# Convolution with the inputs as weights in four column groups, in one program block with the feed-forward

## The chip, the cores and the metric

The kernel runs on one core of a Trainium2 chip. The metric is the device time of one execution in microseconds (us). TensorE is the matmul engine (PE in the profile, PEld its weight loads), VectorE is DVE, ScalarE ACT, GpSimd POOL, SyncE SP; here SP does nothing but issue transfers (DMAs).

## The reference, cut to what matters

```python
x = x + attention(paged_attention(x, ...), ...)        # x is [32, 32, 512]
x = x + ffn(conv(x, lengths, ...), ...)

def conv(u, length, ...):                  # u[b, h, l]: 32 sequences, 32 channels, 512 positions
    mask = (arange(512) < length[:, None])
    u_m = u * mask[:, None, :]
    kernel = ...                           # one filter of 512 taps per channel h
    y = irfft(rfft(u_m, 1024) * rfft(kernel, 1024))[..., :512]     # causal convolution along l
    y = y + u_m * D[:, None]
    return y * mask[:, None, :]

def ffn(x, W_base, b_base, W_router, ...):                  # per token (b, h), 512 features
    base_out = x @ W_base.T + b_base
    weights = sparsemax(x @ W_router.T + b_router)          # 8 experts
    h = einsum('bsd,edr->bser', x, lora_A)                  # rank 16
    return base_out + einsum('bser,bse,ero->bso', h, weights, lora_B)
```

Every product is float32. D is folded into tap 0 of the filter.

## The kernel before, in words

The kernel is a row of program blocks; each ends with all engines meeting. Most of the time goes to the projections and the paged attention (up to about 1180 us). The last three blocks matter here.

**`attend_own` (line 1187)** is the second attention, in a loop over 8 tiles of 128 tokens. Token rows are (b, s), s the channel, so a tile holds 4 sequences (BPT) with all 32 channels. VectorE adds the attention's output to the row of `m.x` (`residual`, line 1573) and writes its masked copy `um` (line 1578, semaphore `masked`); TensorE turns `um` (`turn_um`, line 1394), ScalarE copies it into `m.um_t` (line 1487), which holds, for each of 4 blocks of 128 positions, columns in the order (s, b). Early in the block the filters go to DRAM (`m.lag_dram`), and when the last projection is made SP reads the filters of the first 16 channels back (line 1273). `toeplitz` (line 1181) reads one filter with a row step of one element: partition p gets the filter shifted by p, 512 columns, 256 KB. The ring `m.toep` has 16 slots (TOEP).

**`convolve` (line 1607)** makes, for each of 32 channels, four products that add up in one bank (line 1666): the filter's block d, 128x128, is the weights, and the masked inputs of that channel, 128, 96, 64 and 32 columns, stream. Eight banks go round (RING); slots are reused for channels 16 to 31. The result has the positions on partitions, which is what the feed-forward wants. VectorE multiplies it with the mask and writes it into `m.y_t` at column (b, s) (line 1683). SP issues the base weights, the other feed-forward weights (line 1634) and then one filter after each channel (line 1637). ScalarE and GpSimd split the base weights into a high and a low part (lines 1644, 1651).

**`feed_forward` (line 1688)** goes through 8 tiles. ScalarE copies the tile of `m.y_t` (`fetch`, lines 1718 and 1720), GpSimd makes the low part (line 1747). TensorE: `route` (line 1759, 4 products), `base` (lines 1768 to 1770, 12 products of 512 columns, one pass each), `turn` (line 1775), `lora` (line 1779). VectorE: `route_weights` (lines 1808 to 1819, sparsemax), `finish` (lines 1824 and 1827), which adds `m.x`, the bias and the bank. SP writes the tile out (line 1850). The order on each engine is written out: TensorE runs base(i), turn(i), route(i+1), lora(i); VectorE runs route_weights(i+1), finish(i).

A float32 product is recorded as two records of two passes each; a transpose as one record.

Of the kernel before, what the change touches and what calls it, by code (L numbers as in the profile page):

```python
# [15 lines left out]
P = 128  # L16
# [111 lines left out]
def build(nc, t):  # L128

    ctx = ExitStack()  # L130
    with ctx:
# [14 lines left out]
        m.lag_dram = scratch("lag_dram", [S, L + P])  # L146

# [35 lines left out]
        convolve(nc, t, m)  # L183
        feed_forward(nc, t, m)
# [1002 lines left out]
def attend_own(nc, t, m):  # L1187
# [70 lines left out]
    um_turned, um_copied = sem("um_turned"), sem("um_copied")  # L1258
    PARTS = 16 * 4
# [5 lines left out]
    with scope, nc.Block() as block:  # L1265
        @block.sync
        def _(sp):
# [339 lines left out]
def convolve(nc, t, m):  # L1607
# [14 lines left out]
    m.ffn_in = sem("ffn_in")  # L1622
    weights_in, high_ready, low_ready = sem("ffn_weights_in"), sem("ffn_high_ready"), sem("ffn_low_ready")
    convolved, copied, order = sem("convolved"), sem("conv_copied"), sem("vector_order5")
    u_t = m.um_t.rearrange("p k (s b) -> p k s b", b=B)
    y_t = m.y_t.rearrange("p k (b s) -> p k b s", b=B)

    with nc.Block() as block:
        @block.sync
        def _(sp):  # L1630
# [8 lines left out]
        @block.scalar  # L1639
        def _(act):  # L1640
            act.wait_ge(weights_in, 16)
            for piece in range(KT):
                cols = slice(piece * DM, (piece + 1) * DM)
                nc.scalar.activation(exact(m.base_high[:, cols]), raw[:, cols], ACT.Copy).then_inc(high_ready, 1)

        @block.gpsimd
        def _(pool):
            for piece in range(KT):
                cols = slice(piece * DM, (piece + 1) * DM)
                pool.wait_ge(high_ready, piece + 1)  # L1650
                nc.gpsimd.tensor_tensor(exact(m.base_low[:, cols]), raw[:, cols], m.base_high[:, cols], ALU.subtract).then_inc(low_ready, 1)
            pool.wait_ge(low_ready, KT)

        @block.tensor
        def _(pe):
# [16 lines left out]
        @block.vector  # L1672
        def _(dve):
            dve.sem_inc(copied, LEAD)
            link = link_on(dve, order)
# [221 lines left out]
```

## Time and profile before

| | us |
|---|---|
| median of 3 runs | 1441.63 |
| lowest, highest | 1436.58, 1441.97 |
| the profiled execution, its own time | 1438.34 |
| its span in the trace | 1436.6 |
| convolution, TensorE's first to last product | 1362.25 to 1391.2 |
| feed-forward, from there to the end of the span | 45.4 |

The span is what the trace shows; the time of the execution has 1.7 us around it. TensorE is busy 95% of the span, its weight loads 78%, VectorE 66%. All times in the sections below are microseconds from the span's start, durations of single instructions too unless marked ns.

### The profile page before, as it was taken

To read this page: it belongs to the slowest core of one execution; us is meant where nothing else is said; L and a number is where in the kernel's file an instruction comes from. 1 tells how busy PE (TensorE), PEld (TensorE's weight loads), DVE (VectorE), ACT (ScalarE), POOL (GpSimd) and SP (SyncE) were. 2 spreads that over 40 slices of the span, in tenths; PEclk is the share of its full clock that TensorE was granted. 3 is DMA by queue.
4 is the path that set the end of the run, shared out by engine and by line. 5 is a ranking of instruction groups with operands and counts; after the bars stand their busy time and mean duration, and the time that the engine had idled before them with its cause. 6 is when DMAs were issued, how large, how long until landed. Compare 5 with 4: busy or idle time off the path is not lost. (4 is left out here: it accounts for less than half of the span.)

```text
span 1436.6 us, 30566 instructions
## 1 busy us (share of the span) xinstructions
PE 1371.1 (95%) x8311; PEld 1119.4 (78%) x8311; DVE 954.4 (66%) x2588; ACT 819.7 (57%) x2122; POOL 746.3 (52%) x970
## 2 busy tenths in 40 slices
PE   7999999989999999999999999998989998999998
PEld 5778888868788888888888888887878874656696
DVE  4688878857666766667666767666970028888537
ACT  4689989975555656565556666564322234455312
POOL 1277767774555556555555656554756642122022
PEclk9999999989999999999999999999999999999999
DMA  7543433446778788878787878873111150000341
GB/s 227 152 138 112 135 115 110 133 138 203 221 239 243 239 245 241 242 229 249 233 242 234 246 240 246 239 237 87 52 38 51 51 205 3 0 0 0 128 159 58
DMA packets 246426, 228.39 MB, mean 159 GB/s; under 512 B 29201, under 2 KB 209585, under 8 KB 244593
## 3 DMA queue, kind: packets, MB, share of 16 engines
q1 hardware_dynamic: 216080, 134.70, 32.0%
q0 software_dynamic: 30304, 93.20, 21.3%
q8 instruction: 20, 0.33, 0.1%
q14 instruction: 22, 0.17, 0.0%
HBM read 200.44 MB, written 27.34 MB: 159 GB/s over the span
## 5 line engine op out<-in xcount | busy, mean ns | idle before, releaser
L249 POOL DMA_INDIRECT gathered_values<-in_v,idx_now x256 | 260.5, 1017 | 115.2 <-issue 59.9
L860 DVE CUSTOM_DVE_ANT_0 wk<-psum,wk 128x544 f32<-128x544 f32 x256 | 185.5, 725 | 186.0 <-PE psum L772 178.6
L891 ACT ACTIVATE wk<-psum 128x512 f32<-128x512 f32 x256 | 152.9, 597 | 239.8 <-PE psum L778 239.8
L792 PE MATMUL psum<-wk,gathered_values 128*128 128x128 f32 x2048 | 271.2, 275 | 2.7 <-DMA gathered_values<-v_dram 1.4
L792 PEld LDWEIGHTS psum<-wk,gathered_values 128*128 128x128 f32 x2048 | 248.8, 192 | 4.4 <-DMA gathered_values<-v_dram 2.4
L414 POOL TENSOR_SCALAR roped<-raw,wk 128x128 f32<-128x128 f32 x320 | 185.4, 596 | 103.1 <-DVE raw L596 102.7
L885 ACT ACTIVATE wk<-wk,small 128x544 f32<-128x544 f32 x256 | 191.7, 749 | 29.2 <-DVE small L864 5.0
L771 PE MATMUL psum<-gathered_keys,qb 128*128 128x288 f32 x512 | 171.8, 417 | 15.4 <-DMA gathered_keys<-in_kT 7.9
L628 PE MATMUL psum<-w_high,x_high 128*128 128x512 f32 x384 | 157.4, 410 | 9.4 <-DVE w_low L537 9.4
L778 PE MATMUL psum<-ident,wk 128*128 128x128 f32 x1024 | 154.2, 273 | 1.0 <-DVE wk L840 1.0
L772 PE MATMUL psum<-gathered_keys,qb 128*128 128x256 f32 x512 | 153.1, 381 | 0.0
L630 PE MATMUL psum<-w_high,x_low 128*128 128x512 f32 x384 | 151.0, 393 | 0.0
L629 PE MATMUL psum<-w_low,x_high 128*128 128x512 f32 x384 | 150.8, 393 | 0.0
L778 PEld LDWEIGHTS psum<-ident,wk 128*128 128x128 f32 x1024 | 125.1, 141 | 30.8 <-DVE wk L840 7.6
L840 DVE TENSOR_SCALAR wk<-wk,small 128x512 f32<-128x512 f32 x256 | 125.9, 492 | 0.0
L771 PEld LDWEIGHTS psum<-gathered_keys,qb 128*128 128x128 f32 x512 | 83.1, 192 | 53.2 <-issue 52.2
L772 PEld LDWEIGHTS psum<-gathered_keys,qb 128*128 128x128 f32 x512 | 97.9, 191 | 27.2
L998 POOL TENSOR_TENSOR out_low<-big,out_high 128x1024 fp32r<-128x1024 f32 x30 | 74.6, 2488 | 55.0 <-ACT out_high L1153 55.0
L234 POOL COPY idx_now<-idx 128x4 int32 (+1 forms) x64 | 11.8, 184 | 169.6 <-PE psum L798 166.8
L492 ACT ACTIVATE junk<-raw 128x128 f32<-128x128 f32 x320 | 95.2, 299 | 2.5
L628 PEld LDWEIGHTS psum<-w_high,x_high 128*128 128x128 f32 x384 | 72.7, 189 | 22.6 <-issue 7.3
L1020 PE MATMUL psum<-out_high,wo_high 128*128 128x512 f32 x256 | 81.0, 398 | 8.0 <-POOL wo_low L1002 4.1
(255 smaller groups left out, 2564.1 us busy)
## 6 DMA issues: line engine op xcount, KB each, us to landing
gathered_keys<-in_kT SPq DMA_DIRECT2D x1024, 64.0 KB
q_dram<-stage_q SPq DMA_DIRECT2D x64, 256.0 KB, 2.3
qb<-q_dram POOLq DMA_DIRECT2D x64, 256.0 KB
gathered_values<-in_w SPq DMA_DIRECT2D x11, 1024.0 KB, 5.7
wo_raw<-in_wo SPq DMA_DIRECT2D x32, 256.0 KB, 2.6
big<-lag_dram SPq DMA_DIRECT2D x32, 256.0 KB, 5.2
v_dram<-stage_v SPq DMA_DIRECT2D x64, 64.0 KB, 2.1
k_dram<-stage_q SPq DMA_DIRECT2D x16, 256.0 KB, 2.4
```

What stands on the lines that cost most here:

```text
L249: pool.indirect_dma_start(out=value_block(m, half, k), out_offset=None, in_=t["v"].rearrange("a g k n -> (a g k) n"), in_offset=bass.Indir ...
L414: ins = nc.gpsimd.tensor_scalar(roped[:, g, h * P:(h + 1) * P], raw[:, g, h * P:(h + 1) * P], rinv[:, 4 * g + h:4 * g + h + 1], 1.0, ALU.m ...
L628: nc.tensor.matmul(out, exact(x_high[:, tile, xk]), exact(w_high[:, slot, wk_]), start=(k == 0), stop=False)
L629: nc.tensor.matmul(out, exact(x_high[:, tile, xk]), exact(w_low[:, slot, wk_]), start=False, stop=False)
L630: ins = nc.tensor.matmul(out, exact(x_low[:, tile, xk]), exact(w_high[:, slot, wk_]), start=False, stop=(k == KT - 1))
L771: nc.tensor.matmul(scores_bank(j)[:, 0:first], lhs, kg[:, slot, 0:FIRST, h, :], start=True, stop=True)
L772: nc.tensor.matmul(scores_bank(j)[:, first:LA], lhs, kg[:, slot, FIRST:NPP + 1, h, :], start=True, stop=True).then_inc(scored, 1)
L778: ins = nc.tensor.transpose(turned_bank()[:, k * P:(k + 1) * P], probs[:, j % 4, k * P:(k + 1) * P], m.ident)
L792: ins = nc.tensor.matmul(out_bank(j // HALF)[:, r * P:(r + 1) * P], value_block(m, slot, k)[:, r * D:(r + 1) * D], probs_t[:, j % 2, k * P ...
L860: nc.vector.tensor_tensor_reduce(out=masked[:, j % 2, :], in0=scores_bank(j), in1=mask[:, j // HK, :], scale=1.0, scalar=-3.0e38, op0=ALU. ...
L885: nc.scalar.activation(probs[:, j % 4, :], masked[:, j % 2, :], ACT.Exp, bias=bias[:, j % 4:j % 4 + 1], scale=SCALE, accum_out=row_sum[:, ...
L891: nc.scalar.activation(probs_t[:, j % 2, :], turned_bank(), ACT.Copy).then_inc(p_copied, 1)
```

## The change

The two functions become one, `convolve_and_feed`, with one program block.

- In the convolution the masked inputs of one channel (128 positions x 32 sequences) are the weights and the filter streams, 512, 384, 256 and 128 columns. Four channels form a group; each writes its own 32 partitions of the bank. Eight groups; four banks go round. The rows of the result are (s, b), its columns the positions.
- VectorE masks the 128x512 result by position and length into `y_rows` (two buffers), TensorE turns it with four transposes per group, one group behind the products, ScalarE copies it into `m.y_t`. Columns of `m.y_t` are now in the order (s, b), so one group is one tile of the feed-forward.
- `m.x` has rows (b, s). It is therefore written to DRAM in the order (s, b) in `attend_own`, four transfers of 32 rows a tile, and read back (2 MB) in the new block; VectorE waits for it after the routing of tile 0. The output of a tile leaves in four transfers of 32 rows.
- Tile 0 is fetched by ScalarE after group 2 is copied, and its router products stand on TensorE after the eight groups and the turn of group 6, ahead of the turn of group 7.
- The filters of channels 16 to 31 are read four at a time, when a group has used the slots; the other weights of the feed-forward are read behind them and no longer ahead.

```diff
@@ -144,6 +144,7 @@
         m.k_dram = scratch("k_dram", [2, B, D, HALF * S])
         m.v_dram = scratch("v_dram", [2, B, HALF, S, D])
         m.lag_dram = scratch("lag_dram", [S, L + P])
+        m.x_dram = scratch("x_dram", [TILES, P, DM])
...
-        convolve(nc, t, m)
-        feed_forward(nc, t, m)
+        convolve_and_feed(nc, t, m)
...
+            def store_x(tile):
+                sp.wait_ge(masked, tile + 1 + LEAD)
+                for b in range(BPT):
+                    sp.dma_start(m.x_dram[:, :, :].rearrange("t (g b) n -> (t g) b n", b=B)[:, tile * BPT + b, :], m.x[b * S:(b + 1) * S, tile, :]).then_inc(m.x_stored, 16)
+
+            for tile in range(TILES - 2):
+                store_x(tile)
             sp.wait_ge(made, 3 * TILES + LEAD)
             for i in range(TOEP):
                 toeplitz(sp, m, i, i)
+            for tile in range(TILES - 2, TILES):
+                store_x(tile)
...
-def convolve(nc, t, m):
+def convolve_and_feed(nc, t, m):
 
 
     sem = m.sem
-    RING = 8
-    rev = m.wk[:, 0:KT]
-    mask = m.wk[:, 128:128 + KT * B].rearrange("p (k b) -> p k b", k=KT)
-    rev_in = sem("rev_in")
+    OUTS, TURNED = 4, 6
+    lens_i = m.wk[:, 0:1].bitcast(I32)
+    from_column = m.wk[:, 1:2]
+    y_rows = m.wk[:, 128:128 + 2 * DM].rearrange("p (j n) -> p j n", j=2)
...
-            sp.dma_start(rev, t["consts"][:, C_REV:C_REV + KT]).then_inc(rev_in, 16)
-            sp.dma_start(raw, t["w_base"].rearrange("p k n -> p (k n)")).then_inc(weights_in, 16)
-            for dst, src in ((m.w_rl, t["w_rl"]), (m.lora_b, t["lora_b"]), (m.b_base, row_of(t["b_base"], DM)), (m.b_router, row_of(t["b_router"], EXP))):
-                sp.dma_start(dst, src).then_inc(m.ffn_in, 16)
-            for i in range(S - TOEP):
-                sp.wait_ge(convolved, i + 1)
-                toeplitz(sp, m, TOEP + i, i)
...
-            with pe.Fori(0, S // TOEP) as it:
-                for group in range(TOEP // RING):
-                    for d in range(KT):
-                        for i in range(RING):
-                            slot = group * RING + i
-                            s = TOEP * it + slot
-                            if d == 0:
-                                pe.wait_ge(m.toep_in[slot], 16 * it + 16)
-                                pe.wait_ge(copied, s + 1 - RING + LEAD)
-
-                            ins = nc.tensor.matmul(bank(m, i)[:, d * B:KT * B], m.toep[:, slot, L - (d + 1) * P:L - d * P],
-                                                   u_t[:, 0:KT - d, bass.ds(s, 1), :].rearrange("p k o b -> p k (o b)"),
-                                                   start=(d == 0), stop=(d == KT - 1), skip_group_check=True)
-                            if d == KT - 1:
-                                ins.then_inc(convolved, 1)
...
-            with dve.Fori(0, S // RING) as it:
-                for i in range(RING):
-                    s = RING * it + i
-                    dve.wait_ge(convolved, s + 1)
-                    nc.vector.tensor_tensor(y_t[:, :, :, bass.ds(s, 1)].rearrange("p k b o -> p k (b o)"),
-                                            bank(m, i)[:, 0:KT * B].rearrange("p (k b) -> p k b", k=KT), mask, ALU.mult).then_inc(copied, 1)
-            dve.wait_ge(copied, S + LEAD)
...
+        @block.sync
+        def _(sp):
+            for g in range(BPT):
+                sp.dma_start(lens_i[g * B:(g + 1) * B, :], bass.AP(t["lens2"].tensor, 0, [[1, B], [1, 1]])).then_inc(lens_in, 16)
+            sp.dma_start(raw, t["w_base"].rearrange("p k n -> p (k n)")).then_inc(weights_in, 16)
+            for i in range(S - TOEP):
+                sp.wait_ge(convolved, i // BPT + 1)
+                toeplitz(sp, m, TOEP + i, i)
+            for dst, src in ((m.w_rl, t["w_rl"]), (m.lora_b, t["lora_b"]), (m.b_base, row_of(t["b_base"], DM)), (m.b_router, row_of(t["b_router"], EXP))):
+                sp.dma_start(dst, src).then_inc(m.ffn_in, 16)
+            sp.wait_ge(m.x_stored, 16 * TILES * BPT)
+            sp.dma_start(m.x, m.x_dram.rearrange("t p n -> p t n")).then_inc(m.x_back, 16)
+            out_rows = t["out"].rearrange("(b s) n -> s b n", b=B)
+            for s in out_done:
+                sp.sem_inc(s, 16 * BPT)
+            with sp.Fori(0, TILES // 2) as it:
+                for j in range(2):
+                    sp.wait_ge(finished, 2 * it + j + 1 + LEAD)
+                    for g in range(BPT):
+                        sp.dma_start(out_rows[bass.ds((2 * it + j) * BPT + g, 1), :, :].rearrange("o b n -> (o b) n"),
+                                     result[g * B:(g + 1) * B, j, :]).then_inc(out_done[j], 16)
+            for s in out_done:
+                sp.wait_ge(s, 16 * BPT * (TILES // 2) + 16 * BPT)
...
+            def products(q):
+                if q >= OUTS:
+                    pe.wait_ge(rows_masked, q - OUTS + 1)
+                for g in range(BPT):
+                    s = BPT * q + g
+                    pe.wait_ge(m.toep_in[s % TOEP], 16 * (s // TOEP) + 16)
+                for k in range(KT):
+                    for g in range(BPT):
+                        s = BPT * q + g
+                        ins = nc.tensor.matmul(bank(m, q % OUTS)[g * B:(g + 1) * B, 0:L - k * P], u_t[:, k, s, :], m.toep[:, s % TOEP, k * P:L],
+                                               start=(k == 0), stop=(k == KT - 1), skip_group_check=True)
+                ins.then_inc(convolved, 1)
+
+            def turn_rows(q):
+                pe.wait_ge(rows_masked, q + 1)
+                if q >= 2:
+                    pe.wait_ge(rows_copied, q - 1)
+                for k in range(KT):
+                    ins = nc.tensor.transpose(bank(m, TURNED + q % 2)[:, k * P:(k + 1) * P], y_rows[:, q % 2, (KT - 1 - k) * P:(KT - k) * P], m.ident)
+                ins.then_inc(rows_turned, 1)
+
+            for q in range(TILES):
+                products(q)
+                if q >= 1:
+                    turn_rows(q - 1)
...
             route(0, 0)
+            turn_rows(TILES - 1)
+            pe.wait_ge(low_ready, KT)
+            pe.wait_ge(rows_copied, TILES)
...
+            turn_order = link_on(dve, conv_order)
+            dve.wait_ge(lens_in, 16 * BPT)
+            turn_order(nc.vector.tensor_scalar(from_column, lens_i, -1.0, float(L), ALU.mult, ALU.add))
+            for q in range(TILES):
+                dve.wait_ge(convolved, q + 1)
+                if q >= 2:
+                    dve.wait_ge(rows_turned, q - 1)
+                nc.vector.scalar_tensor_tensor(y_rows[:, q % 2, :], m.keys, from_column, bank(m, q % OUTS), ALU.is_ge, ALU.mult).then_inc(rows_masked, 1)
...
-                dve.wait_ge(out_done[j], 16 * it + 16)
+                dve.wait_ge(out_done[j], 16 * BPT * it + 16 * BPT)
...
+            dve.wait_ge(m.x_back, 16)
...
-            for s in out_done:
-                sp.sem_inc(s, 16)
-            with sp.Fori(0, TILES // 2) as it:
-                for j in range(2):
-                    sp.wait_ge(finished, 2 * it + j + 1 + LEAD)
-                    sp.dma_start(t["out"][bass.ds((2 * it + j) * P, P), :], result[:, j, :]).then_inc(out_done[j], 16)
...
+            def copy_rows(q):
+                act.wait_ge(rows_turned, q + 1)
+                nc.scalar.activation(m.y_t[:, :, q * P:(q + 1) * P], bank(m, TURNED + q % 2).rearrange("p (k n) -> p k n", k=KT), ACT.Copy).then_inc(rows_copied, 1)
...
+            for q in range(TILES):
+                copy_rows(q)
+                if q == 2:
+                    act.wait_ge(rows_copied, 1)
+                    fetch(0, 0)
+            act.wait_ge(rows_copied, TILES)
```

## Rows read from the trace of the kernel before

**Rows 1.** The chain that ended last: start, length, what.

```profile
1392.50 0.64 ACT wk L1718
1393.27 2.15 PE psum L1759 x8
...
1399.03 0.93 PE psum L1759 x8
```

**Rows 2.** Timeline of TensorE, tiles 1 and 2: start, length, line, operation, count.

```profile
1400.25 0.80 PE L1768 MATMUL psum<-w_base_high,y_high 128*128 128x512 f32 x1
1400.88 0.40 PE L1769 MATMUL psum<-w_base_low,y_high 128*128 128x512 f32 x1
...
1403.40 0.27 PE L1775 MATMUL psum<-ident,wk 128*128 128x128 f32 x1
...
1404.89 0.79 PE L1768 MATMUL psum<-w_base_high,y_high 128*128 128x512 f32 x1
```

**Rows 3.** By stage: us, busy PE, PEld, DVE, ACT, POOL, clock, DMA share, GB/s.

```profile
1362.20:1391.20 29.00, 28.91 (x256) 28.81 (x256) 7.61 (x32) 2.19 (x4) 4.97 (x4) 1.00 0.66 209
...
1393.20:1396.60 3.40, 3.33 (x11) 3.02 (x12) 1.00 (x3) 1.48 (x3) 2.50 (x2) 0.50 0.00 0
```

**Rows 4.** Line 1666: the convolution's products, ns min/median/max, first and last start.

```profile
L1666 PE MATMUL psum<-big x256: 248/275/372, 1362.3 to 1390.9; 128*128 x128
```

**Rows 5.** Timeline at the start of the convolution.

```profile
1360.89 0.60 ACT L1487 ACTIVATE big<-psum 128x512 f32<-128x512 f32 x1 [6.02 <-PE psum L1394]
...
1362.25 0.37 PE L1666 MATMUL psum<-big 128*128 x1 [1.40 <-DVEq L1674]
```

**Rows 6.** Timeline of the scores and the turn behind them, 32-column and full-width work.

```profile
1340.83 1.93 PE L1360 MATMUL psum<-big 128*32 128x256 f32 x32 [0.65 <-DVE big L1552]
...
1342.69 0.66 PE L1394 MATMUL psum<-ident,big 128*128 128x128 f32 x4
```

**Rows 7.** Timeline around a switch of form and back, TensorE and its weight loads.

```profile
1350.68 1.09 PE L1368 MATMUL psum<-ident,wk 128*128 128x128 f32 x8 [0.96 <-DVE wk L1571]
...
1351.53 0.71 PE L1400 MATMUL psum<-w_qk_high,ct_high 128*128 128x512 f32 x2
...
1352.17 2.06 PE L1380 MATMUL psum<-wk,big 128*64 128x32 f32 x64
...
1354.16 0.30 PEld L1400 LDWEIGHTS psum<-w_qk_high,ct_high 128*128 128x128 f32 x2
```

**Rows 8.** VectorE's mask of tile 5.

```profile
1321.67 0.75 DVE L1578 SCALAR_TENSOR_TENSOR big<-keys,small,big 128x512 f32<-128x512 f32 x1 [0.15 <-DVE big L1576]
```

**Rows 9.** First 16 filter loads of SP; base weights, last us to landing.

```profile
1335.95 8.62 SPq L1184 DMA_DIRECT2D big<-lag_dram  x16
...
big<-in_w_base SPq DMA_DIRECT2D x1, 1024.0 KB, 4.9
```

**Rows 10.** Output: issue steps in ns; two stores, size, us to landing.

```profile
L1850 SPq FUSED_REGOPS  x8: 46/53/66, 1404.3 to 1433.9; - x8
...
L1850 SPq DMA_DIRECT2D out_x<-qb x8: 332/333/351, 1404.4 to 1434.1; - x8
...
out_x<-qb SPq DMA_DIRECT2D x8, 256.0 KB, 2.0
...
v_dram<-stage_v SPq DMA_DIRECT2D x64, 64.0 KB, 2.1
```

**Rows 11.** Busy time in shorter stretches, columns as in rows 3.

```profile
1364.00:1368.00 4.00, 4.00 (x39) 4.00 (x38) 0.00 (x0) 0.92 (x2) 0.21 (x1) 1.00 0.98 389
1370.00:1374.00 4.00, 4.00 (x39) 4.00 (x38) 0.27 (x2) 0.00 (x0) 2.76 (x3) 1.00 1.00 254
1370.00:1383.00 13.00, 13.00 (x120) 13.00 (x118) 2.63 (x12) 0.00 (x0) 2.76 (x3) 1.00 1.01 309
```

**Rows 12.** Timeline of VectorE: the routing of tile 1, first and last step.

```profile
1399.99 0.17 DVE L1808 TENSOR_TENSOR wk<-psum,big 128x8 f32<-128x8 f32 x1 [1.69 <-PE psum L1759]
...
1402.46 0.29 DVE L1819 TENSOR_TENSOR wk<-psum,wk 128x128 f32<-128x128 f32 x1
```

More of the change, by code:

```diff
@@ L1710, in feed_forward @@
     with nc.Block() as block:
-        @block.scalar
-        def _(act):
-            for s in (y_ready, y_high_ready, l_copied):
-                act.sem_inc(s, LEAD)
-            def fetch(tile, j):
-                act.wait_ge(based, tile + 1 - 2 + LEAD)
-                nc.scalar.activation(y_tile[:, j, :].rearrange("p (k n) -> p k n", k=KT), m.y_t[:, :, bass.ds(tile * P, P)],
-                                     ACT.Copy).then_inc(y_ready, 1)
-                nc.scalar.activation(exact(m.y_high[:, j, :].rearrange("p (k n) -> p k n", k=KT)), m.y_t[:, :, bass.ds(tile * P, P)],
-                                     ACT.Copy).then_inc(y_high_ready, 1)
-            def lora(tile, j):
-                act.wait_ge(l_turned, tile + 1 + LEAD)
-                act.wait_ge(summed, tile + 1 - 2 + LEAD)
-                nc.scalar.activation(lora_t[:, j, :], bank(m, 6 + j)[:, 0:P], ACT.Copy).then_inc(l_copied, 1)
-            def iteration(it, last):
-                fetch(2 * it + 1, 1)
-                lora(2 * it, 0)
-                if not last:
-                    fetch(2 * it + 2, 0)
-                lora(2 * it + 1, 1)
-            fetch(0, 0)
-            with act.Fori(0, TILES // 2 - 1) as it:
-                iteration(it, False)
-            iteration(TILES // 2 - 1, True)
@@ L1740, in _ @@
         @block.gpsimd
         def _(pool):
+            for piece in range(KT):
+                cols = slice(piece * DM, (piece + 1) * DM)
+                pool.wait_ge(high_ready, piece + 1)
+                nc.gpsimd.tensor_tensor(exact(m.base_low[:, cols]), raw[:, cols], m.base_high[:, cols], ALU.subtract).then_inc(low_ready, 1)
             pool.sem_inc(y_low_ready, LEAD)
@@ L1841, in _ @@
             iteration(TILES // 2 - 1, True)
[L1843 to L1852 removed]
+        @block.scalar
@@ new lines, in _, with fetch, lora, iteration @@
+        def _(act):
+            def copy_rows(q):
+                act.wait_ge(rows_turned, q + 1)
+                nc.scalar.activation(m.y_t[:, :, q * P:(q + 1) * P], bank(m, TURNED + q % 2).rearrange("p (k n) -> p k n", k=KT), ACT.Copy).then_inc(rows_copied, 1)
+            act.wait_ge(weights_in, 16)
+            for piece in range(KT):
+                cols = slice(piece * DM, (piece + 1) * DM)
+                nc.scalar.activation(exact(m.base_high[:, cols]), raw[:, cols], ACT.Copy).then_inc(high_ready, 1)
+            for s in (y_ready, y_high_ready, l_copied):
+                act.sem_inc(s, LEAD)
+            def fetch(tile, j):
+                act.wait_ge(based, tile + 1 - 2 + LEAD)
+                nc.scalar.activation(y_tile[:, j, :].rearrange("p (k n) -> p k n", k=KT), m.y_t[:, :, bass.ds(tile * P, P)],
+                                     ACT.Copy).then_inc(y_ready, 1)
+                nc.scalar.activation(exact(m.y_high[:, j, :].rearrange("p (k n) -> p k n", k=KT)), m.y_t[:, :, bass.ds(tile * P, P)],
+                                     ACT.Copy).then_inc(y_high_ready, 1)
+            def lora(tile, j):
+                act.wait_ge(l_turned, tile + 1 + LEAD)
+                act.wait_ge(summed, tile + 1 - 2 + LEAD)
+                nc.scalar.activation(lora_t[:, j, :], bank(m, 6 + j)[:, 0:P], ACT.Copy).then_inc(l_copied, 1)
+            def iteration(it, last):
+                fetch(2 * it + 1, 1)
+                lora(2 * it, 0)
+                if not last:
+                    fetch(2 * it + 2, 0)
+                lora(2 * it + 1, 1)
+            for q in range(TILES):
[4 more added lines that the diff above has]
+            act.wait_ge(rows_copied, TILES)
+            with act.Fori(0, TILES // 2 - 1) as it:
+                iteration(it, False)
+            iteration(TILES // 2 - 1, True)
```

39 lines of the change are left out of this document (6 added, 33 removed).

## Prediction

> **What bounds the kernel now.** I read the chain of waits first, since only work on it can change the end. It is nearly all TensorE from 1393.27 us to the last tile [rows 1]: the feed-forward is bound by TensorE, 4.64 us a tile (first base product of tile 1 at 1400.25, of tile 2 at 1404.89 [rows 2]). Then the table by stage: in the convolution, 1362.2 to 1391.2, TensorE and its weight loads are both busy all the time while VectorE has 7.6 us, ScalarE 2.2 and GpSimd 5.0 [rows 3]. The line's own rows tell why: 256 records (two to a product) in 28.9 us are 113 ns each. The 128 products have 80 columns on average, and a two-pass record of 80 columns at 2.4 GHz needs 67 ns; the router's, of 136 columns, takes 0.93/8 = 116. So the stage runs at the pace of full 128x128 weight loads, not of its columns [rows 1, 4]. Last, the seam between the two stages: the products end near 1391.2, ScalarE copies tile 0 at 1392.50 and the router starts at 1393.27; TensorE idled for those 2 us, and its granted clock is 0.50 (1.2 GHz) from 1393.2 to 1396.6, where the eight router records take 2.15 us instead of 0.93 [rows 1, 3].
>
> **Products in column groups.** Both forms multiply the same numbers; after the change the inputs (32 columns of weights) stand in the array and 512, 384, 256 and 128 filter columns stream, four channels side by side. The 16 products of four channels stream 4 x 1280 columns, each four times (two records of two passes): 5120 x 4 / 2.4 GHz = 8.53 us if they run one by one, and a quarter, 2.13 us, if the four column groups run together. The trace has this very form in the attention scores: 16 products of 256 columns, 32 records, take 1.93 us from first start to last end [rows 6]; one by one they would stream 6.83 us, together 1.71 us, plus the 0.18 us by which a record outlasts its stream (0.40 us for one pass of 512 columns, 0.213 [rows 2]). So four at a time is what this engine does, and different data stream into the four groups there as well. I take 2.13 us a group, 8 x 2.13 = 17.07 us.
>
> **Turning the rows back.** New: four full-width transposes a group. Eight take 1.09 us and four 0.66 [rows 6, 7], so 0.107 each, 0.43 a group. They change the array between 32-column and full-width work and back. Into a grouped form: the two full-width products at 1351.53 end 0.71 us later, so the last of them (0.39 long) started at 1351.85 and streamed until 1352.06; the grouped form starts at 1352.17, 0.11 late. Out of it: 64 records at 1352.17 end at 1354.23, the last started 0.22 before, and the next weight load is at 1354.16, about 0.12 after its 27 ns of stream. The first transpose of four costs 0.07 more (0.66 against 0.27 + 3 x 0.107). Sum 0.30 a group; the ends are 0 (all overlapped) and 0.54 (each of the two switches paying the 0.18 us tail in full, and the first weights of each form) [rows 2, 6, 7]. I take 0.30 as these rows are the same kinds of switch. By 1362.35 + 17.07 + 6 x 0.73 the last product ends at 1383.8, and the turn of group 6 at 1384.5. The Trainium skill, page "TensorEngine Tiling (Array Packing)", section "Key Properties", says that changing the tiling mode drains TensorE. With a full drain each time the group would pay the upper end and the sum would be 7 x 0.24 = 1.7 us worse; the rows show the next form 0.11 to 0.12 us behind the stream, before the modelled end of the last record, so less than that.
>
> **Tile 0 beside the last groups, and the seam.** ScalarE fetches tile 0 after group 2, GpSimd splits it; both have little else. The router of tile 0 (0.93) runs at 1384.5 to 1385.4, under it VectorE masks group 7 (0.75 at most [rows 8], from 1384.0), then the last turn (0.43 + 0.17 tail) to 1386.05 and ScalarE's copy (0.60 [rows 5]) to 1386.7. The first base product starts at 1386.75. TensorE idles 0.7 us there; it idled 1.4 us before 1362.25 and was granted 1.00 behind that [rows 3, 5], so I charge no slow clock. Before, at the steady pace, the first base product would start at 1395.9 (second product of tile 1 at 1400.88 [rows 2], less 4.64, less 0.33 that the first takes when it waits for nothing). **Gain 9.15 us.** No barrier is left there; VectorE's mask writes, most of its 7.6 us [rows 3], were off the path and go. The new masks, 8 x 0.75 us, and copies, 8 x 0.60, have 2.86 us a group to run in; ScalarE waits for the base weights (landed 4.9 us after issue [rows 9]) and splits them in 2.19 [rows 3] before its first copy, done near 1371, and the first wait of TensorE on a copy comes at 1372. Cost nothing, unless the weights land 1.5 us later.
>
> **SyncE and the transfers.** In the attention block it stores x in 32 transfers of 64 KB. Tiles 0 to 5 are masked by 1322.4 and its filter loads only start at 1335.95 [rows 8, 9], so they are free; tile 6 goes after the loads, off the path. Tile 7 is masked some 0.75 us (its four transposes) before ScalarE copies it at 1360.89 [rows 5], so at 1360.1; four issues at 0.33 [rows 10] end at 1361.5, as late as ScalarE's last copy (1361.49 [rows 5]): 0.1 us at the block's end. In the new block four tiny loads and the base weights end near 1363.5; the second 16 filter loads now come four at a time behind groups 0 to 3, issued by 1374.5 (16 issues took 8.62 us before, 0.54 each [rows 9]), then four weight loads, then 2 MB of x. In all 1.05 + 4.19 + 0.80 + 2.10 = 8.14 MB from 1364. The engines carried 389 GB/s in 1364 to 1368, 254 in 1370 to 1374 and 309 over 1370 to 1383, at a share of 0.98 to 1.01 [rows 11]. At 309 for the filters, 389 for the rest the sum is 13.6 + 10.1 = 23.7 us, and 1 us to land: filters by 1381.3 (group 7 wants its own at 1381.6), weights by 1383.5 (router: 1384.5), x by 1389. VectorE waits for x ahead of the routing of tile 1, behind which stand finish(0) and TensorE's turn of tile 1. Before, that routing began 4.1 us after the start of the first base product and was ready 0.65 us early (1402.75 against 1403.40 [rows 2, 12]): x is late from 1391.5. Hidden, with 2.5 us to spare; at 254 GB/s throughout it lands at 1397, 5.5 us late; at 389 throughout it is there at 1386. I charge 0.3 us. The Trainium skill, page "DMA: Bandwidth & Descriptors", section "Specifications", gives 358 GB/s as the limit of HBM for a core; by it x would land near 1388, hidden too, though the row of 1364 to 1368 stands above it with 389.
>
> **Output.** Each tile leaves in four transfers of 64 KB instead of one of 256. Between tiles 4 x 0.39 us are hidden under 4.64. At the end the fourth is issued three issues later: 3 x (0.333 + 0.053) = 1.2 us [rows 10]. A 64 KB store lands in 2.1 us and a 256 KB one in 2.0 [rows 10], so none of it comes back. **Loss 1.2 us.**
>
> **Sum.** 9.15 - 0.1 - 0.3 - 1.2 = 7.55, 7.5 us. Against the profiled execution's own 1438.34 us that is 1430.8. This execution is 3.3 us under the median shown (1441.63); the same share, 0.52%, off the median gives **1434.1 us**. About 0.5% (7.2 us) is what a measurement of this kernel can tell from no change, so the forecast stands on that line.
>
> **Rivals.**
> - *Slower: the accumulating groups do not all overlap.* The scores never accumulate and write half a bank at a time; here each group adds onto the same bank while others do. Were only two to run together, a group of channels takes 4.27 us, 17.1 us more in all, net 9.6 slower: 1451. It decides against the change from 0.94 us more a group (7.5/8), a pitch of 3.8 instead of 2.86. Against it stand the 1.93 us [rows 6]. Chance 8%.
> - *The transfers become the bound.* 8.14 MB instead of 6.04 stand in the stage, 2 MB of them ahead of a VectorE wait. At 254 to 280 GB/s x lands at 1394 to 1397, 2.5 to 5.5 us late, or the weights hold up the router, which stands ahead of the last turn: 1437 to 1440. For it speaks the stretch 1370 to 1374, against it 309 and 389 in the wider ones. Chance 20%; with another 5% that it is much worse (weights and x both over 8 us late) and ends slower.
> - *Switches of form are free or the tail is shorter.* Then some 2 us more: 1432. Chance 20%.
> - *The change doesn't do what it says:* the weights of the router arrive after everything else and tile 0 is routed serially, costing 0.93 plus a wait and a slow clock at the start of the base products, some 2 to 4 us: 1437. Chance 5%.
> - My forecast, within 2 us: 42%.
>
> **How the numbers follow.** Faster by over 0.5% takes the free-switch case (0.20) and a bit over half of the forecast (0.24): 0.44. Slower by over 0.5%: the first rival and the bad end of the second, 0.13. Within: the rest, 0.43. The range 1429 to 1442 takes in a gain of 9.5 us with the spread of the runs at its low end, and the transfer-bound cases at its high one; outside stay the two slower cases.
>
> **What would show it.** Right: grouped product records in eight bursts at a pitch near 2.86 us, from 1362.4 to 1384; the first base product near 1386.8 at clock 1.00; VectorE's wait on the x load absent or under 1 us; the base products at 4.64 us a tile; the last store issued 1.2 us later than before relative to the last sum. Wrong: records of 512 columns starting 213 ns apart on average, where 107 are due, means groups run in pairs; a TensorE idle ahead of groups 4 to 7 that ends with a filter load, or a VectorE idle that ends with x, means transfers bound it; a clock of 0.50 behind 1384 means the seam was kept.

## The result, and the profile after

| | before | after |
|---|---|---|
| median of 5 runs, us | 1440.76 | 1431.25 |
| lowest, highest | 1436.26, 1441.97 | 1428.91, 1433.89 |
| ratio of the two, 95% interval | | 0.9942 (0.993 to 0.9955) |
| profiled execution: own time, span | 1438.34, 1436.6 | 1431.25, 1429.5 |
| T0, start of the last turn of the masked inputs | 1360.20 | 1358.53 |
| T0 to the end of the span | 76.40 | 70.97 |

The change gives 0.58%, 7.1 us between the profiles. T0 is the start of the last four transposes in `attend_own`, the last work of TensorE that both kernels share. Of the 7.1 us, 5.43 lie behind T0, and 1.67 lie ahead of it. Over the 13 profiles that hold this edit or a variant of it T0 lies between 1358.5 and 1363.4, on average at 1361.2, later than the 1360.20 of the one profile of before. So nothing shows the 1.67 to be a gain of the edit, and below the stretch from T0 to the end is compared.

Timeline of the kernel after, from the last turn in the attention block to the third group, TensorE and what matters of the others:

```profile
1358.50 1.70 SPq L1276 DMA_DIRECT2D x_dram<-big  x4
1358.53 0.66 PE L1404 MATMUL psum<-ident,big 128*128 128x128 f32 x4 [0.18 <-DVE big L1588]
1359.22 0.60 ACT L1497 ACTIVATE big<-psum 128x512 f32<-128x512 f32 x1 [6.02 <-PE psum L1404]
1360.59 1.71 SPq L1663 DMA_DIRECT2D wk<-in_lens  x4
1361.51 4.51 PE L1712 MATMUL psum<-big 128*32 128x512 f32 x64 [2.33 <-PEq L1266]
1365.22 0.15 DVE L1778 TENSOR_SCALAR wk<-wk 128x1 f32<-128x1 int32 x1 [6.75 <-DMA wk<-in_lens]
1366.22 0.66 PE L1721 MATMUL psum<-ident,wk 128*128 128x128 f32 x4 [0.19 <-DVE wk L1783]
1366.80 2.36 PE L1712 MATMUL psum<-big 128*32 128x512 f32 x32
1369.10 0.66 PE L1721 MATMUL psum<-ident,wk 128*128 128x128 f32 x4
1369.68 2.36 PE L1712 MATMUL psum<-big 128*32 128x512 f32 x32
```

The first product stands 2.98 us behind T0; before it was 2.05, from the same turn to the first row at line 1666 [rows 5]. The idle is 2.33 us where it was 1.40. From there the groups follow at 1369.68 - 1366.80 = 2.88 us. The lengths reach VectorE late, which costs the first turn 0.19.

The same view at the end of the convolution, with the first base products of tiles 0 to 2:

```profile
1382.31 2.36 PE L1712 MATMUL psum<-big 128*32 128x512 f32 x32 [0.98 <-DMA big<-lag_dram]
1385.09 1.09 PE L1734 MATMUL psum<-big,wk 128*128 128x136 f32 x8
1386.02 0.60 PE L1721 MATMUL psum<-ident,wk 128*128 128x128 f32 x4
1386.66 0.60 ACT L1835 ACTIVATE big<-psum 128x512 f32<-128x512 f32 x1 [0.77 <-PE psum L1721]
1387.69 0.49 PE L1743 MATMUL psum<-w_base_high,y_high 128*128 128x512 f32 x1 [1.07 <-ACT big L1835]
1388.02 0.40 PE L1744 MATMUL psum<-w_base_low,y_high 128*128 128x512 f32 x1
1391.78 0.17 DVE L1795 TENSOR_TENSOR wk<-psum,big 128x8 f32<-128x8 f32 x1 [3.19 <-PE psum L1734]
1392.04 0.80 PE L1743 MATMUL psum<-w_base_high,y_high 128*128 128x512 f32 x1
...
1424.96 0.69 DVE L1814 TENSOR_TENSOR qb<-wk,psum 128x512 f32<-128x512 f32 x1 [1.06 <-issue]
```

Group 7 waits 0.98 us for its filters. The router no longer takes 2.15 us, as it did at [rows 1], but 1.09 with its tail, and the base products start 1.67 us behind the last turn. The last sum ends at 1425.65, 3.85 us before the end of the span; before these were 2.69 (1433.22 + 0.69 to 1436.6).

The table by stretch: us, busy PE, PEld, DVE, ACT, POOL, clock, DMA share, GB/s. The first is the first two groups, the second groups 2 to 7, the third the seam:

```profile
1361.50:1366.00 4.50, 4.49 (x64) 2.26 (x64) 0.74 (x2) 0.00 (x0) 0.00 (x0) 1.00 0.27 40
1366.00:1382.30 16.30, 15.13 (x187) 7.42 (x185) 4.57 (x7) 6.58 (x12) 6.25 (x5) 1.00 1.03 370
1384.70:1387.70 3.00, 1.93 (x17) 1.69 (x17) 1.98 (x8) 1.33 (x3) 0.00 (x0) 1.00 0.92 339
```

Weight loads are down to half of the time where they filled the stage [rows 3], the transfers now fill it (1.03), and the clock is 1.00 throughout.

### The profile page after: what moved, and what is told of

Its sections match the earlier page's. It is cut to its first block and busy times, and to the rows that moved or that the text cites. A ratio compares the mean times of both kernels' runs of the same rounds, so it can differ in the third digit from the quotient of the medians.

```text
span 1429.5 us, 30595 instructions
## 1 busy us (share of the span) xinstructions
PE 1365.1 (95%) x8343; PEld 1101.4 (77%) x8343; DVE 953.3 (67%) x2564; ACT 824.2 (58%) x2130; POOL 746.3 (52%) x970
```

## The experiments

All are made from the kernel after. "Idle" is TensorE's ahead of the first product, "first two" the time of the first 64 records.

| run | median, us | T0 | to first product | idle | first two | filter wait | T0 to end |
|---|---|---|---|---|---|---|---|
| after | 1431.25 | 1358.53 | 2.98 | 2.33 | 4.51 | 0.98 | 70.97 |
| changed again | 1436.03 | 1362.95 | 3.01 | 2.36 | 6.20 | none | 71.35 |
| x held | 1434.63 | 1361.51 | 2.99 | 2.33 | 6.21 | none | 71.39 |
| lengths early | 1433.53 | 1360.41 | 2.99 | 2.33 | 6.20 | none | 71.39 |
| base early | 1433.96 | 1362.15 | 3.00 | 2.35 | 6.20 | none | 70.05 |
| x late | 1445.95 | 1363.39 | 2.98 | 2.33 | 6.20 | none | 80.81 |
| steps behind | 1434.35 | 1362.57 | 2.37 | 1.72 | 4.51 | none | 70.03 |
| two blocks | 1435.44 | 1359.24 | 2.37 | 1.72 | 4.51 | none | 74.46 |
| one transfer | 1436.62 | 1359.24 | 2.49 | 1.83 | 4.51 | none | 73.96 |
| bridged | 1432.61 | 1360.30 | 3.21 | 1.16 | 4.51 | 0.94 | 70.90 |
| seams closed | 1432.36 | 1362.56 | 2.02 | 1.36 | 4.51 | none | 66.54 |
| closed and bridged | 1426.92 | 1361.30 | 2.03 | 0.67 | 4.51 | none | 66.30 |

Channel order (below, 1470.16) is not in the table. x held, lengths early, base early, x late, steps behind and channel order have one time each.

**The changed kernel again.** Nothing is edited; the unchanged file beside the kernel before once more.

> The changed kernel once more, unaltered. Counted from the last turn of the masked inputs to the end of the span, the profile of the changed kernel is 5.4 us shorter than that of the kernel before; the other 1.7 us of their difference lie ahead of it, in code that the change leaves alone. Theory (that part is chance): the ratio comes out near 0.996, 5 to 6 us. Rival (the change also makes the paged attention faster, by where its buffers lie in DRAM): 0.994 again, and the turn early again.

Ratio 0.9957 (0.9941 to 0.9974), 1436.03 against 1441.65. The start of its block differs from the profile above, and so does the clock there (timeline, and the table by stretch):

```profile
1362.95 0.66 PE L1404 MATMUL psum<-ident,big 128*128 128x128 f32 x4 [0.18 <-DVE big L1588]
1365.96 6.20 PE L1712 MATMUL psum<-big 128*32 128x512 f32 x64 [2.36 <-PEq L1266]
...
1365.90:1369.40 3.50, 3.44 (x33) 1.87 (x37) 0.15 (x1) 0.00 (x0) 0.00 (x0) 0.63 0.42 110
```

With the same idle of 2.3 us the clock is down behind it, and the first two groups take 1.69 us more. It was so in 6 of the 7 profiles with an idle of 2.3 us, the seventh being the profile after. This is a cost of the change that the profile after doesn't show. The stretch is worth 76.40 - 71.35 = 5.05 us here, and 5.43 there. The turn was not early again (T0 at 1362.95), as the theory wanted.

**Is it the order of the products that makes them overlap?**

```diff
-                for k in range(KT):
-                    for g in range(BPT):
+                for g in range(BPT):
+                    for k in range(KT):
                         s = BPT * q + g
```

> The same products, but channel by channel: the four blocks of one channel, all in one column group, follow each other, then the next channel. Theory (products start in the order of the program, and one that has to wait for its column group holds up those behind it): nearly no overlap, 8.5 us a group of channels instead of 2.36, the stage 45 to 50 us longer, some 1478. Rival (the engine lets the products of another column group pass): 2.4 us a group, 1431.

Timeline, one group and the turn behind it:

```profile
1379.32 6.94 PE L1712 MATMUL psum<-big 128*32 128x512 f32 x32
1386.19 0.66 PE L1721 MATMUL psum<-ident,wk 128*128 128x128 f32 x4
```

The groups of records by form in a short stretch of it, 1380.84 to 1381.32 (count, then busy us, mean ns, idle before):

```profile
L1712 PE MATMUL psum<-big 128*32 128x512 f32 x2 | 1.0, 604 | 0.0
L1712 PE MATMUL psum<-big 128*32 128x256 f32 x2 | 0.6, 380 | 0.0
L1712 PE MATMUL psum<-big 128*32 128x384 f32 x1 | 0.5, 486 | 0.0
L1712 PE MATMUL psum<-big 128*32 128x128 f32 x1 | 0.3, 272 | 0.0
```

1470.16 us. The same 32 records take 6.94 us instead of 2.36, so 4.58 more, and eight groups of it are 36.6 us, which accounts for the 35.9 by which the stretch (107.29) is longer than in the run above. But 6.94 is less than 8.53 us, so something overlaps, and the second view tells what: each channel has two records of each size, and those of 512 columns seen here belong to the next channel, since this channel's own started at 1379.32 and 1379.78. The next channel's first starts at 1380.86, while three records of this one (256, 128 and 128 columns) have still to start. So a channel takes 1.53 us to the next instead of 2.13; within a channel the records start a full stream apart (0.32 us at 384 columns). The theory of full serial order and the rival that others pass freely are both wrong in part. The four-fold overlap was had only with neighbouring products in different column groups. So a group of four channels has a pitch of 2.88 us against 3.6 before (28.95/8), but 7.46 in channel order (2.88 + 4.58), and the order decides on which side the change ends.

**Column groups without the merged block.** The convolution in column groups keeps a block of its own; tile 0 is fetched and routed behind its end.

```diff
+    def conv_rest(block):
...
         @block.sync
         def _(sp):
...
             sp.dma_start(m.x, m.x_dram.rearrange("t p n -> p t n")).then_inc(m.x_back, 16)
+
+        conv_rest(block)
+    with nc.Block() as block:
+        @block.sync
+        def _(sp):
             out_rows = t["out"].rearrange("(b s) n -> s b n", b=B)
```

> The products in column groups alone: after the last group's rows are copied the program block ends, and the feed-forward is a block of its own that begins with the fetch and the router of tile 0. My theory (the seam is worth a part of its own): behind the last copy come 0.8 us of meeting, 0.64 of fetch, and a router at the slow clock (2.15 us instead of 0.93), so the first base product starts 2 to 3 us later than in the changed kernel, and the time is about 1434 (ratio to before 0.996). Rival (the merged block gives nothing, since the router's 0.93 us are only moved): first base product within 0.5 us of the changed kernel, 1431. Rival (the seam is the whole gain): as slow as before.

Ratio 0.997 (0.9957 to 0.9983). Timeline of the seam, and its stretch:

```profile
1384.97 0.66 PE L1688 MATMUL psum<-ident,wk 128*128 128x128 f32 x4 [0.28 <-DVE wk L1706]
1387.79 2.15 PE L1772 MATMUL psum<-big,wk 128*128 128x136 f32 x8 [2.16 <-ACT wk L1864]
1389.77 0.79 PE L1781 MATMUL psum<-w_base_high,y_high 128*128 128x512 f32 x1
...
1387.70:1391.20 3.50, 3.42 (x11) 3.02 (x12) 1.08 (x4) 1.50 (x3) 2.50 (x2) 0.50 0.02 9
```

The seam of before is back, the wait of 2.16 us and the clock of 0.50 behind it with it. With a block of their own the column groups are worth 76.40 - 74.46 = 1.94 us, and the merged block 74.46 - 70.97 = 3.49 us more (3.11 against the repeat), the larger part of the gain. From the last turn to the first base product it saves 4.80 - 1.67 = 3.13 us, and from there to that of tile 1 6.33 - 4.35 = 1.98, where the clock was 0.50. It gives back 1.76 us ahead of the last turn (27.49 us from T0 instead of 25.73): this run has TensorE's four steps (below) in its second block, and neither the filter wait nor the router in line. The first base product is 1.37 us later from T0, less than the 2 to 3 expected.

**Where the 0.93 us ahead of the first product come from.** TensorE raised four semaphores at the head of the block.

```diff
-            for s in (routed, based, l_turned, summed):
-                pe.sem_inc(s, LEAD)
...
                 products(q)
+                if q == 1:
+                    for sm in (routed, based, l_turned, summed):
+                        pe.sem_inc(sm, LEAD)
```

> Alone: the four semaphore steps of TensorE that stand at the head of the block move behind the products of group 1. In the changed kernel TensorE starts 2.98 us after the last turn of the masked inputs, in the kernel before 2.05, with the feed-forward in a block of its own 2.37. Theory (0.6 us of it are these four steps): 2.4 us here. Rival (it is SyncE's four stores and the length loads): 2.98 still.

```profile
1364.94 4.51 PE L1709 MATMUL psum<-big 128*32 128x512 f32 x64 [1.72 <-PEq L1266]
...
1370.40 0.66 PE L1718 MATMUL psum<-ident,wk 128*128 128x128 f32 x4 [0.94 <-DVE wk L1783]
```

The first product stands 2.37 us behind T0 instead of 2.98: 0.61 for four steps, 0.15 each, and the clock holds. The run with two blocks, whose first block has no steps either, stands at 2.37 too. Of what is won 0.94 goes to a wait for the first mask, because the lengths still land late. T0 to the end is 70.03, 1.32 less than in the repeat.

**The lengths loaded early**, in the attention block:

```diff
+            m.lens_in = sem("lens_in5")
+            for g in range(BPT):
+                sp.dma_start(m.wk[g * B:(g + 1) * B, 0:1].bitcast(I32), ...).then_inc(m.lens_in, 16)
             sp.wait_ge(lag_made, 1)
...
-            for g in range(BPT):
-                sp.dma_start(lens_i[g * B:(g + 1) * B, :], ...).then_inc(lens_in, 16)
```

> Alone: the four length loads of the new block are issued at the head of the attention block. In the runs of the merged kernel they land 6.5 to 6.9 us after VectorE's last mask, the first mask of the new block starts up to 2 us late, and TensorE waits 0.2 to 0.9 us at its first turn. Theory: that wait goes, the base weights are issued 1.7 us earlier and ScalarE's first copy comes earlier; 0.2 to 0.9 us less between the last turn and the end. Rival: the turn waits for something else, no change.

71.39, as in the runs with the low clock and late lengths (71.35, 71.39): the 0.2 to 0.9 us expected did not come. The run tells nothing of their price: with the first two groups at 6.20 us the mask is ready in time anyway. They matter once the clock holds (0.94 above).

**Idle products over the gap.** Does the idle time cause the low clock?

```diff
             turn_um(TILES - 1)
+            idle_products(6)
```

> The changed kernel with six idle products (results unused, 0.23 us each, the kernel has such ones already) behind the last turn of the attention block, so that TensorE idles 1 us and not 2.3 before the first group. In four of the five profiles with an idle stretch of 2.3 us there, TensorE's granted clock was 0.50 (1.2 GHz) behind it and the first two groups took 6.2 us instead of 4.5; in the five with 1.4 to 1.8 us it was 1.00. Theory (the stretch without work costs the clock): 4.5 us for the first two groups, and on the average of the runs 1 to 1.5 us less than the changed kernel, ratio near 0.995. Rival (the clock falls because of the 32-column products): 6.2 us again.

```profile
1363.51 4.51 PE L1713 MATMUL psum<-big 128*32 128x512 f32 x64 [1.16 <-PEq L1266]
...
1381.07 2.36 PE L1713 MATMUL psum<-big 128*32 128x512 f32 x32 [0.94 <-DMA big<-lag_dram]
```

With 1.16 us idle the first two groups take 4.51 at clock 1.00, though their start is later (3.21 behind T0). That supports it: idles of 0.67 to 1.83 us were never followed by the low clock here (before and six variants), 2.3 us in six profiles of seven. In time little came of it: 0.94 us went to the wait for filters, 70.90 in all, ratio 0.996 (0.9946 to 0.9974), no better than the repeat's 0.9957. One profile of one variant is behind this, so the cause is supported and not proved.

**The load of x.** It is held back until seven groups are done, and in a second run until the first base products are:

```diff
             sp.wait_ge(m.x_stored, 16 * TILES * BPT)
+            sp.wait_ge(convolved, TILES - 1)
```

> The load of x (2 MB) is issued only when group 6 is done, not right behind the filters. TensorE waited 0.98 us for the filters of group 7 in the changed kernel. Theory (the x load, issued at 1375.9, takes its share of the engines while the last filters are still in the queue): the wait is under 0.3 us, and x, landing 6 to 7 us after issue near 1388, is still ahead of its use at 1391.8: 0.7 to 1 us less. Rival (the filters are late by their own volume and that of the base weights): the wait stays at 1 us; then x may come near its use, 0 to 1 us more.

```diff
             sp.wait_ge(m.x_stored, 16 * TILES * BPT)
+            sp.wait_ge(based, 1 + LEAD)
```

> The load of x is issued only when the base products of tile 0 are done, at about 1390.6, so that it must land behind its use. Theory of the prediction (the load is hidden until VectorE's routing of tile 1 wants to start, near 1391.8, with 0.65 us of slack behind it, and costs one for one from there): issued at 1390.6 and landed 6 to 7 us later near 1397, VectorE waits about 5 us and the end comes 4 to 5 us later. Rival (later tiles make it up): under 2 us later.

x held gave no filter wait, but neither did the repeat with x free, so it doesn't show that x took the filters' bandwidth. The traces have the landing of the last filter instead: 8.7 us after its issue in the kernel after and 8.5 in bridged, the two with the wait, and 5.7 to 7.6 in the ten others of the merged kernel and its variants in the same product order. With x held it took 6.2 us and in the repeat, with x free and the same low clock, 5.7. That speaks against x. Both waits fell among the seven profiles whose first groups were quick; what makes the last filter land late stays open. In x late the load was issued at 1396.0. Waits of VectorE (us, count, mean), then the timeline, then the stretch of the load:

```profile
DVE wk L1796 <- DMA big<-x_dram: 11.8, 1, 11.8
...
1407.94 0.47 PE L1751 MATMUL psum<-ident,wk 128*128 128x128 f32 x1 [7.39 <-DVE wk L1807]
1408.21 2.02 PE L1735 MATMUL psum<-big,wk 128*128 128x136 f32 x8
...
1396.30:1405.40 9.10, 4.25 (x20) 2.92 (x18) 0.00 (x0) 1.13 (x3) 1.30 (x1) 0.98 0.68 230
```

The wait on x is real in this run: TensorE idles 7.39 us for it, its router behind runs at the low clock (2.02), and the stretch is 80.81 - 71.35 = 9.46 us longer. In the kernel after x landed at 1375.92 + 13.7 = 1389.6, 2.2 us ahead of the step that wants it (1391.78): hidden, with little to spare.

**One transfer a tile** instead of four, for x and for the output:

```diff
-                for b in range(BPT):
-                    sp.dma_start(m.x_dram...[:, tile * BPT + b, :], m.x[b * S:(b + 1) * S, tile, :]).then_inc(m.x_stored, 16)
+                sp.dma_start(m.x_dram[:, :, :].rearrange("t (g b) n -> b (t g) n", b=B)[tile * BPT:(tile + 1) * BPT, :, :], m.x[:, tile, :]).then_inc(m.x_stored, 16)
...
-                    for g in range(BPT):
-                        sp.dma_start(out_rows[bass.ds((2 * it + j) * BPT + g, 1), :, :].rearrange("o b n -> (o b) n"),
-                                     result[g * B:(g + 1) * B, j, :]).then_inc(out_done[j], 16)
+                    sp.dma_start(out_rows[bass.ds((2 * it + j) * BPT, BPT), :, :], result[:, j, :]).then_inc(out_done[j], 16)
```

> Each tile of x is stored, and each tile of the output written, by one transfer of 256 KB over three dimensions instead of four of 64 KB. Theory (SyncE's issues are the cost: 1.2 us at the end, and about 1.2 at the end of the attention block, where the four stores of tile 7 keep SyncE 1.7 us): 2.2 to 2.5 us less, about 1429. Rival (a transfer whose rows lie 64 KB apart lands later than four small ones): the end is not shorter, 1431.

The expectation fell: ratio 0.9987 (0.9976 to 0.9998). The last tile in the timeline, and the stretch behind its issue:

```profile
1424.69 0.69 DVE L1811 TENSOR_TENSOR qb<-wk,psum 128x512 f32<-128x512 f32 x1 [1.30 <-DMA out_x<-qb]
1425.57 0.54 SPq L1677 DMA_DIRECT2D out_x<-qb  x1
...
1426.00:1432.00 6.00, 0.00 (x0) 0.00 (x0) 0.00 (x0) 0.00 (x0) 0.00 (x0) 0.51 0.23 75
```

The last sum ends at 1425.38, the span at 1433.2, 7.8 us later instead of 3.85, and the transfer before it holds up that sum. A share of 0.23 is a quarter of the 16 engines: the transfer's outermost dimension is 4. The Trainium skill, page "DMA: Bandwidth & Descriptors", section "Why a DMA increments its semaphore by 16 and not by 1", says that a transfer is spread over the largest number of engines, up to 16, that divides the outermost dimension of both its sides; that would be 4 here, and the trace agrees with its share of 0.23. So the four transfers of the output are no waste. At the start one store of x in place of four brings the first product from 2.98 to 2.49 us behind T0, 0.49 where 1.2 were expected.

**The base products' wait**, which was for the last copy, though the products of tile 0 don't read it:

```diff
             pe.wait_ge(low_ready, KT)
-            pe.wait_ge(rows_copied, TILES)
+            pe.wait_ge(rows_copied, TILES - 1)
```

> Alone: the first base product waits for ScalarE's copy of group 6 and no longer for that of group 7. In every run of the merged kernel TensorE idles 1.07 us there, 0.4 of it after the copy has ended. Theory: the wait goes and the first base product starts 0.45 us after the start of the last four transposes (1.67 us in the changed kernel), 1.0 to 1.2 us less to the end. Rival: TensorE then waits as long at the turn or the router of tile 1, because ScalarE's fetch is no earlier: under 0.3 us.

```profile
1389.98 0.60 PE L1721 MATMUL psum<-ident,wk 128*128 128x128 f32 x4
1390.33 0.47 PE L1743 MATMUL psum<-w_base_high,y_high 128*128 128x512 f32 x1
```

0.35 us from turn to base product instead of 1.67: 1.32 gone, and the stretch is 71.35 - 70.05 = 1.30 shorter.

**All seams closed.** The steps behind group 1, the lengths early, the base wait as above; besides, SyncE and ScalarE share the last store of x and of the output, two transfers each.

```diff
+            act.wait_ge(masked, TILES + LEAD)
+            for b in range(BPT // 2, BPT):
+                act.dma_start(m.x_dram...[:, (TILES - 1) * BPT + b, :], m.x[b * S:(b + 1) * S, TILES - 1, :]).then_inc(m.x_stored, 16)
...
+            act.wait_ge(finished, TILES + LEAD)
+            for g in range(BPT // 2, BPT):
+                act.dma_start(out_rows[(TILES - 1) * BPT + g, :, :], result[g * B:(g + 1) * B, 1, :]).then_inc(out_done[1], 16)
```

> The changed kernel with what the traces show left over: the four semaphore steps of TensorE behind group 1, the four length loads in the attention block, the stores of the last tile of x and of the output shared between SyncE and ScalarE (two each), and the first base product waiting only for the copy of group 6. Theory, from the last turn to the end: 0.6 + 0.9 us at the start of the convolution (first product 1.6 us or so after the last turn's end instead of 2.3), 1.0 at the first base product, 0.7 at the end: 3 us less than the changed kernel, about 68 us from the turn to the end, 1428. Rival (the issues on ScalarE cost what they save, and the engines meet later for another reason): within 1 us of the changed kernel.

```profile
1364.58 4.51 PE L1716 MATMUL psum<-big 128*32 128x512 f32 x64 [1.36 <-PEq L1266]
...
1388.07 0.47 PE L1750 MATMUL psum<-w_base_high,y_high 128*128 128x512 f32 x1
```

The first product stands 2.02 us behind T0, 0.35 less than with the steps moved alone: that is what sharing the stores gives back. ScalarE pays for its two, since its last copy starts 0.86 us behind T0 instead of 0.69. From 70.03 to 66.54 are 3.49 us: 0.35 here, 0.94 turn wait, 1.32 seam, and 0.79 at the end (last sum to end 3.03 instead of 3.82), 3.40 in all. Ratio 0.9934 (0.9909 to 0.9958).

**Closed and bridged**: the same with three idle products behind the last turn.

```diff
             turn_um(TILES - 1)
+            idle_products(3)
```

> The kernel with its seams closed and three idle products behind the last turn. Its runs spread from 1428.0 to 1437.7. Theory (the spread comes from the clock falling or not in the 1.4 us that TensorE idles before the first group): a narrower spread and a median near 1429, ratio 0.992. Rival (the spread is that of the paged attention ahead): the same spread and median, 0.9935.

66.30, ratio 0.9919 (0.9901 to 0.9937), 1426.92 us: the best kernel of the study by its median, though its interval meets those of the seams closed (0.9909 to 0.9958) and of the change (0.993 to 0.9955). That the idle products add anything isn't shown: 0.24 us in the stretch, all of it at the end of the span. Its four times spread less (1425.55 to 1429.36) than the six of the seams closed (1427.98 to 1437.70), as the theory wanted. But the median of before had itself moved from 1441.65 to 1438.08 between the two comparisons, and the profile of the seams closed shows no low clock to be cured, so the cause of the spread stays open.

## Why the prediction was right, and where it wasn't

The forecast was 1434.1 us, 0.52% under its median; the measured ratio is 0.58% under, and 1431.25 lies in the range. But that the profiles' 7.1 us come so near the sum of 7.5 is luck: behind T0 the gain is only 5.43, and 1.67 came from code that is the same.

- **Products in column groups: right.** 2.36 us from first start to last end (2.13 and the tail), pitch 2.88 against 2.86. The first rival, pairs of groups at 4.27 us, is out for this order of the products; channel by channel it would have been worse than that rival.
- **Switches and turns: right.** 0.66 for four transposes. The pitch is 2.88, where the upper end of the forecast's switches would make it 3.10.
- **Seam at the end: right in kind, 0.32 short.** Last turn to base product 1.67 us where I had 1.35; 0.43 of it lie behind the end of ScalarE's copy (1387.26 to 1387.69). The clock was 1.00, and the router stood ahead of the last turn (1385.09), as put.
- **Start of the block: the step that failed.** I charged 0.1 us for SyncE's stores; it was 0.93. I let the four issues take 0.33 each, from rows of the output [rows 10]; they took 1.70. And I didn't read TensorE's own head of the new block: four semaphore steps, 0.61 us. Sharing the stores gave back 0.35, one store for four 0.49; with the steps that is 0.96 to 1.10, a little over the 0.93, so the split between the two is not exact.
- **Clock at the start: missed.** I took 1.4 us idle and clock 1.00 from before [rows 5]; the 0.93 us make it 2.33, and in six of seven such profiles 1.69 us of low clock follow. The profile after is the exception, so its 70.97 look better than the kernel is at this place.
- **Transfers: right that x is hidden**, too low for the filters: 0.98 us for 0.3 charged. Counted from T0, x landed at 31.1 us where I had 28.8 (1389 - 1360.2), and the last filters let group 7 start at 23.8 where I had them at 21.1. x was hidden all the same, with 2.2 us to spare for 2.5, as the use came later too. That 1389.6 and the forecast's 1389 agree on the span's own time is due to the early T0, so it is luck. In most profiles the filter wait isn't there. The base weights needed 6.5 us, not 4.9, at no cost.
- **Output: right.** 3.85 - 2.69 = 1.16 us against 1.2. Base products 4.63 to 4.66 us a tile apart, forecast 4.64: right.

The second base product of tile 0 stands 29.49 us behind T0; before, at the steady pace, 1400.88 - 4.64 - 1360.20 = 36.04. So 6.55 us were gained there where I had 8.75 (9.15 - 0.1 - 0.3). Of the missing 2.20, the start holds 0.83, the filters 0.68, the seam 0.32, the first turn's wait 0.19, the pitch 7 x 0.02 = 0.14. Less 1.16 for the output these are the 5.4.

Of the two comparisons, the repeat (5.6 us between medians, interval 3.7 to 8.5) agrees with 5.1 to 5.4 of local gain; the first (9.5 us, interval 6.5 to 10.1) is more than the stretch behind T0 can give. What the code ahead of T0 did in those executions can't be read from one profile of each, and stays open.

## What to carry to other kernels

Products whose weights have 32 columns took about a quarter of their summed streams' time here when four of them stood side by side in program order (2.36 of 8.53 us), and most of the whole when they didn't (6.94): write the loop so that neighbours differ in their column group. When two program blocks are merged, count what each engine issues at the head of the new one, semaphore steps and transfers too, because the slowest engine's list is idle time for TensorE, and a low clock may stand behind it (6 of 7 profiles with 2.3 us of idle, none of 7 with 0.67 to 1.83). Compare stretches from a shared anchor near the edit: a total can be right for reasons that don't belong to the change.

## What the runs showed of the hardware that I had not expected

- The clock behind an idle of 2.3 us was down in six profiles (first 64 records 6.20 us) and up in one (4.51), with the same instructions.
- A 256 KB store with 4 as its outermost dimension moved at 75 GB/s and a share of 0.23; the span ended 7.8 us after the last sum, where four stores of 64 KB needed 3.85.
- One load of 2 MB alone in the queue took 9.4 us, 230 GB/s at a share of 0.68, though the filters and weights before it ran at 370 and 1.03.
- In channel order the next channel's first record starts, in another column group, ahead of three records of the channel before it: 1.53 us a channel instead of 2.13, and 6.94 us a group instead of 8.53.
- Four steps on semaphores at the head of TensorE's block put its first product 0.61 us later, 0.15 each.
